# Two-layer graph attention: first turns reordered, transposes of the identity added, late weight splits on GpSimd, shift taken from the score reduction

## Chip, core and metric

One core of a Trainium2 chip runs the whole kernel in one launch. The metric is the device time of that launch in microseconds, the median of several runs. Lower is better.

## What is computed

32 graphs of 256 nodes with 256 features pass through two attention layers with residuals. Each layer reads a LayerNorm with ReLU of its input; the first layer has a second LayerNorm with gamma and beta of its own. Layer 0 has 8 heads, layer 1 has 4, each of 64 columns. The adjacency matrix masks the scores (in layer 0 the diagonal is always allowed).

```python
def L0(x, mask, gamma, beta, w_qkv, w_out, b_out):     # layer 1: 4 heads, no norm of its own
    h = layernorm(x) * gamma + beta
    q, k, v = split(h @ w_qkv.T, 3)                     # 8 heads of 64
    scores = where(mask | eye, q @ k.T * 64 ** -0.5, -1e9)
    return (softmax(scores) @ v) @ w_out.T + b_out

h = maximum(layernorm(x), 0)
x = x + L0(h, adj, ...)
h = maximum(layernorm(x), 0)
x = x + L1(h, adj, ...)
```

## The kernel before, in words

Everything is written out by hand for each engine, with semaphores between them. A graph is a tile of 128 partitions by two row tiles (T = 2) by 256 columns; its features have K = 2 chunks. Matrix products of layer inputs and weights are made in three passes: each operand is split into a high part (`fp32r`, written by ScalarE as a copy) and a low part (the rest, a subtraction), and high x high, high x low and low x high are summed in PSUM (`products`, L777). So each weight needs `weights_high` (ScalarE, L381) and `weights_low` (VectorE, L484) before its first product, and each activation a copy by ScalarE and a subtraction by VectorE.

The loop runs over turns n from -1 to 33, each of three steps, S = 3n, 3n + 1, 3n + 2, and each step handles four heads. Steps 0 and 1 of turn n are the two halves of layer 0 of graph n, step 2 is layer 1 of graph n - 1. The engines work in the order of their own code. On TensorE a step is: `attend(S - 2)` (probabilities times values, L727), `score(S)` (L752, two halves of two heads), some jobs, `turn_probs(S - 1)` (transposes of the probabilities, L769), some jobs. A job is one of: `turn0`, `turn1` (transposes of the normalized input, L849), `qk0`, `qk1` (queries and keys of two heads), `v0`, `v1` (values), `out0`, `out1` (output projections). `JOBS` gives each one of three PSUM banks and the graph it works for: `("qk0", 0)` and `("qk0", 1)` are made a turn ahead, `("qk0", 2)` and `("qk0", 3)` in the turn itself. The first graph's `turn0` and its first two `qk0` jobs run in turn -1.

For each head of a step: VectorE's `take_scores` (L506) adds the mask to the scores in PSUM, writes them to SBUF and keeps each row's maximum in `maxima`; a short operation (`make_shift`, L500) multiplies the maxima by -1/8 into `shift`, one for each head, issued behind the next head's first take. ScalarE's `exps` (L389) makes exp(scores / 8 + shift) and the row sums, VectorE inverts the sums (L520), GpSimd's `normalize` (L301) multiplies, TensorE transposes, and ScalarE's `copy_turned` (L398) brings the result to SBUF.

LayerNorm: VectorE finds the moments (`norm0_x`, `norm0_relu`, `norm1_moments`), GpSimd makes the inverse root (`scale0`, L318 to L328; `scale1`), VectorE applies it (`norm0_apply`, L563, writes `h0`; `norm1_apply`, L578, writes `h1`). `h0` is transposed (`turn0`), scaled by gamma and beta to `h0T` (L606), and split into `h0T_hi` (ScalarE, L415) and `h0T_lo` (VectorE, `h0_low`, L626). `make_mask0` (L635) makes the mask of layer 0 from the adjacency and `off_diagonal`.

Loads are issued by SyncE (SP) in the order of its code: x, then 16 loads for the query and key columns of layer 0 (L252, 64 KB each), the value columns, the adjacency, the other weights. ScalarE's queue issues gamma, beta and the two bias tiles. The splits of the value columns of layer 0 (W0_V), the output weights (WO0_ALL) and both weights of layer 1 (W1_ALL, WO1_ALL) stand in turns 0 and 1, on ScalarE and VectorE.

## Time and profile before

| what | value |
|---|---|
| median of 3 runs | 1143.6 us (1142.96 to 1144.71) |
| profiled execution, its own time | 1142.93 us |
| its span | 1141.2 us |
| mean granted clock of TensorE | 0.994 |
| busy: TensorE, VectorE, ScalarE, GpSimd | 1107.4, 896.2, 819.1, 567.2 us |
| chain of waits: share of TensorE | 95% |

A busy share is an average over the whole span; the kernel has a start, a long stretch of equal turns, and an end, which the windows show apart. Durations of TensorE's matmuls overlap, so their spacing, not their length, tells what a row of them costs. The granted clock is the level at which the chip lets TensorE run: 1.00 is 2.4 GHz, 0.50 is 1.2 GHz.

### The profile page before, as it was taken

Reading aid. Unit: us, or ns where it says so; the run is one execution under the profiler, and the core shown is the slowest. Engines: PE = TensorE matmul, PEld = TensorE weight load, DVE = VectorE, ACT = ScalarE, POOL = GpSimd, SP = SyncE. Lnnn points to the kernel's source line nnn. Section 1 sums busy time; section 2 is a strip of 40 time slices with the busy share of each in tenths; the row PEclk is TensorE's granted clock in tenths of the full one; section 3 lists DMA queues with packets and bytes.
Section 4 is the critical chain, followed back from the end, with each engine's and each line's share of the span. In section 5 each row is a group of like instructions: output and inputs, shape, how many; then the busy total and the mean of one; then the engine's idle time right before and its main releaser. Section 6 shows DMA issues by size and latency. Waiting matters only on the chain.

```text
span 1141.2 us, 28606 instructions
## 1 busy us (share of the span) xinstructions
PE 1107.4 (97%) x9856; PEld 978.5 (86%) x9856; DVE 896.2 (79%) x3432; ACT 819.1 (72%) x2377; POOL 567.2 (50%) x650
## 2 busy tenths in 40 slices
PE   4989999999999999999999999999999999999996
PEld 4779898989898989898989898989898989898974
DVE  5778787888787888787888787888787788887753
ACT  4667776777776867677867677867677867677863
POOL 2354545454545454545454555454555455555442
PEclk9899999999999999999999999999999999999999
DMA  5000111110111110111110111110011110011000
GB/s 164 22 24 4 33 32 34 34 34 4 34 31 34 34 34 7 31 32 34 34 34 10 27 32 34 34 34 13 25 31 34 34 34 13 24 32 34 22 13 20
DMA packets 47886, 34.87 MB, mean 31 GB/s; under 512 B 19584, under 2 KB 46976, under 8 KB 47744
## 3 DMA queue, kind: packets, MB, share of 16 engines
q1 hardware_dynamic: 47168, 32.52, 10.0%
q8 instruction: 81, 1.33, 0.5%
q10 hardware_dynamic: 576, 0.53, 0.2%
q14 instruction: 61, 0.50, 0.1%
HBM read 24.64 MB, written 8.39 MB: 29 GB/s over the span
## 4 chain that ended last, share of the span: by engine, by line
PE 95%; DVE 2%; ACT 2%; DMA 0%; issue 0%; POOL 0%; SPq 0%; POOLq 0%; DVEq 0%
PE jobs L777 48%; PE attended L727 16%; PE head L769 14%; PE head L752 13%; PE jobs L849 3%; ACT probs L389 1%; DMA weights<-in_w 0%; DVE probs L506 0%; DVE weights_lo L484 0%; ACT probsT L398 0%; ACT attn_hi L405 0%; DVE attn_lo L526 0%; POOL probs L301 0%; DVE h L563 0%; DVE qk_lo L589 0%
## 5 line engine op out<-in xcount | busy, mean ns | idle before, releaser
L301 POOL TENSOR_TENSOR probs<-probs,inverse 128x512 f32<-128x512 f32 x384 | 412.0, 1087 | 504.5 <-DVE inverse L520 504.4
L389 ACT ACTIVATE probs<-probs,shift 128x256 f32<-128x256 f32 x768 | 381.0, 500 | 119.8 <-DVE shift L500 119.8
L506 DVE CUSTOM_DVE_ANT_0 probs<-head,mask 128x256 f32<-128x256 f32 x768 | 291.5, 418 | 0.2 <-issue 0.2
L398 ACT ACTIVATE probsT<-head 128x512 f32<-128x512 f32 x384 | 195.6, 592 | 6.6 <-PE head L769 6.4
L727 PE MATMUL attended<-probsT,values 128*64 128x256 f32 x1536 | 188.3, 388 | 0.7 <-ACT probsT L398 0.7
L769 PE MATMUL head<-identity,probs 128*128 128x128 f32 x1536 | 185.5, 274 | 3.5 <-POOL probs L301 3.0
L769 PEld LDWEIGHTS head<-identity,probs 128*128 128x128 f32 x1536 | 172.5, 141 | 9.1 <-POOL probs L301 3.9
L777 PE MATMUL jobs<-h0T_hi,weights_hi 128*128 128x256 f32 x512 | 153.1, 299 | 2.7 <-DVE h0T_lo L626 2.6
L727 PEld LDWEIGHTS attended<-probsT,values 128*64 128x64 f32 x1536 | 102.2, 137 | 55.8 <-issue 2.0
L389 ACT ACTIVATION_READ_ACCUMULATOR probs<-probs,shift 128x1 f32 x768 | 146.9, 191 | 0.0
L777 PE MATMUL jobs<-h0T_lo,weights_hi 128*128 128x256 f32 x512 | 144.6, 282 | 0.0
L777 PE MATMUL jobs<-h0T_hi,weights_lo 128*128 128x256 f32 x512 | 144.4, 282 | 0.0
L752 PE MATMUL head<-qk_hi 64*128 64x256 f32 x768 | 120.1, 309 | 6.7 <-DVE qk_lo L589 6.3
L589 DVE TENSOR_TENSOR qk_lo<-jobs,qk_hi 128x512 fp32r<-128x512 f32 x128 | 87.5, 684 | 48.5 <-ACT qk_hi L419 48.4
L405 ACT ACTIVATE attn_hi<-attended 128x512 fp32r<-128x512 f32 x96 | 57.6, 600 | 85.1 <-PE attended L727 85.1
L777 PE MATMUL jobs<-weights_hi,attn_hi 128*128 128x256 f32 x384 | 108.1, 282 | 2.8 <-DVE attn_lo L526 2.8
L526 DVE TENSOR_TENSOR attn_lo<-attended,attn_hi 128x512 fp32r<-128x512 f32 x96 | 66.4, 692 | 56.5 <-ACT attn_hi L405 54.4
L752 PEld LDWEIGHTS head<-qk_hi 64*128 64x128 f32 x768 | 72.8, 186 | 43.7 <-issue 35.6
L752 PE MATMUL head<-qk_lo,qk_hi 64*128 64x256 f32 x768 | 108.9, 280 | 0.0
L777 PE MATMUL jobs<-weights_hi,attn_lo 128*128 128x256 f32 x384 | 108.4, 282 | 0.0
L752 PE MATMUL head<-qk_hi,qk_lo 64*128 64x256 f32 x768 | 108.4, 279 | 0.0
L777 PE MATMUL jobs<-weights_lo,attn_hi 128*128 128x256 f32 x384 | 108.3, 282 | 0.0
(73 smaller groups left out, 2495.1 us busy)
## 6 DMA issues: line engine op xcount, KB each, us to landing
x_in<-in_x SPq DMA_DIRECT2D x32, 256.0 KB, 3.1
x_again<-in_x SPq DMA_DIRECT2D x32, 256.0 KB, 3.5
out_x<-y SPq DMA_DIRECT2D x32, 256.0 KB, 2.2
adj<-in_adj SPq DMA_DIRECT2D x64, 64.0 KB, 2.5
weights<-in_w SPq DMA_DIRECT2D x16, 64.0 KB, 3.0
weights<-in_w SPq DMA_DIRECT2D x1, 768.0 KB, 6.7
bias_rows<-in_bias ACTq DMA_DIRECT2D x2, 256.0 KB, 4.8
weights<-in_w SPq DMA_DIRECT2D x1, 512.0 KB, 4.6
```

The costliest lines, as they stand in the source:

```text
L301: pool.tensor_tensor(head, head, inverse[:, S % 2, h, :].unsqueeze(2).to_broadcast([P, T, N]), ALU.mult).then_inc(probs_written, 1)
L389: last = act.activation(head, head, ACT.Exp, bias=shift[:, S % 2, h, t:t + 1], scale=SCALE, accum_out=sums[:, S % 2, h, t:t + 1])
L398: act.activation(probsT[:, h, :, :], head_bank[h][:, :].rearrange("p (t n) -> p t n", t=T), ACT.Copy).then_inc(probsT_written, 1)
L405: act.activation(attention_output(S, attn0_hi, attn1_hi), attended[:, :].rearrange("p (q n) -> p q n", q=2), ACT.Copy).then_inc(attn_high, 1)
L506: last = dve.tensor_tensor_reduce(out=probs[:, k, h, t, :], in0=head_bank[h][:, t * N:(t + 1) * N], in1=mask[:, t, :], scale=1.0, scalar=L ...
L526: dve.tensor_tensor(attention_output(S, attn0_lo, attn1_lo), attended[:, :].rearrange("p (q n) -> p q n", q=2), attention_output(S, attn0_ ...
L589: dve.tensor_tensor(qk0_lo[:, p, :], jobs[b][:, :], qk0_hi[:, p, :].bitcast(F32), ALU.subtract).then_inc(job_drained[b], 1)
L727: last = pe.matmul(attended[HEAD * e:HEAD * (e + 1), q * N:(q + 1) * N], v, probsT[:, 2 * q + e, t, :], start=(t == 0), stop=(t == T - 1))
L752: last = pe.matmul(head_bank[2 * q + e][:, t * N:(t + 1) * N], a[rows, t * P:(t + 1) * P], k[rows, N:2 * N], start=(c == 0), stop=(c == 2))
L769: last = pe.transpose(head_bank[h][:, c * N + t * P:c * N + (t + 1) * P], probs[:, S % 2, h, t, c * P:(c + 1) * P], identity[:, :])
L777: last = pe.matmul(out_ap, a(c), b(c), start=(c == 0 and m == 0), stop=(c == chunks - 1 and m == 2))
L849: last = pe.transpose(jobs[b][:, k * N + t * P:k * N + (t + 1) * P], h[:, t, k * P:(k + 1) * P], identity[:, :])
```

## The change

- The shift comes out of `take_scores`: the reduction multiplies by -1/8 and keeps the minimum, which is the shift itself, and writes the scaled and negated scores; `exps` then uses scale -1 and waits for `scores_taken`. `make_shift`, `maxima` and their semaphore are gone.
- TensorE runs 32 transposes of the identity ahead of its first turn and 24 behind the first `turn0` (`warm`), into a bank whose contents nobody reads.
- The low parts of W0_V, WO0_ALL, W1_ALL and WO1_ALL are made by GpSimd: the first two in turn -1 behind `scale0`, the last two at the end of turn 0. Their high parts on ScalarE move to turn -1 (W0_V ahead of `("qk0", 0)`, WO0_ALL ahead of `("qk0", 1)`) and to the end of turn 0 (WO1_ALL); W1_ALL stays.
- In turn -1 VectorE applies the norm ahead of the first weight split. In turn 0 it applies the next graph's norm ahead of `invert(S, 2)` of step 1. The split of `("qk0", 3)` goes forward in turn 0 (behind the second head's exps on ScalarE, behind the second inverse on VectorE) and, on VectorE, in turn 1 (ahead of `norm1_apply`).
- The 16 loads of query and key columns become 8 of 128 KB, and the bias tiles are loaded by SP behind the last weights.

```diff
@@ -15,7 +15,7 @@
 MASKED = -3.0e38
-LOWEST = -3.4e38
+HIGHEST = 3.4e38
@@ -56,6 +56,7 @@
     BANKS = 3
+    WARM = (32, 24)
     SPLIT = ("qk0", "qk1", "turn0", "turn1")
@@ -127,6 +128,7 @@
         W0_V, WO0_ALL, W1_ALL, WO1_ALL = range(4, 8)
+        LATE = [W0_V, WO0_ALL, W1_ALL, WO1_ALL]
         parts = [(pair_columns(w0_raw, p), pair_columns(w0_hi, p), pair_columns(w0_lo, p)) for p in range(PAIRS0)] + [
@@ -174,8 +176,8 @@
         probs = sb("probs", [P, 2, HEADS, T, N])
-        maxima = sb("maxima", [P, 2, HEADS, T])
         shift = sb("shift", [P, 2, HEADS, T])
@@ -202,6 +204,7 @@
         w_low = sem("w_low")
+        w_low_late = sem("w_low_late")
         x_stats = sem("x_stats")
@@ -227,7 +230,6 @@
         scores_taken = sem("scores_taken")
-        shift_written = sem("shift_written")
         exps_written = sem("exps_written")
@@ -246,10 +248,9 @@
             def load_pair(p):
+                raw, loaded = pair_columns(w0_raw, p), pair_columns(w0_in, p)
                 for k in range(K):
-                    for half in range(2):
-                        at = half * INNER0 + p * PAIR
-                        sp.dma_start(w0_raw[:, k, at:at + PAIR], w0_in[:, k, at:at + PAIR]).then_inc(w_loaded[p], 16)
+                    sp.dma_start(raw[:, k], loaded[:, k]).then_inc(w_loaded[p], 16)
@@ -266,6 +267,8 @@
                     sp.dma_start(wo1_raw, wo1.rearrange("(k p) c -> p k c", p=P)).then_inc(w_loaded[WO1_ALL], 16)
+                    sp.dma_start(bias0_rows[:, :, :], bias0.partition_broadcast(P)).then_inc(bias_loaded, 16)
+                    sp.dma_start(bias1_rows[:, :, :], bias1.partition_broadcast(P)).then_inc(bias_loaded, 16)
                 if exists(n):
@@ -292,6 +295,11 @@
+
+            def weights_low(part):
+                raw, hi, lo = parts[part]
+                pool.wait_ge(w_high, part + 1)
+                pool.tensor_tensor(lo, raw, hi.bitcast(F32), ALU.subtract).then_inc(w_low_late, 1)
@@ -359,6 +367,9 @@
                 scale0(n + 1)
+                if n == FIRST_TURN:
+                    weights_low(W0_V)
+                    weights_low(WO0_ALL)
                 normalize(S, 2)
@@ -367,26 +378,27 @@
                 normalize(S, 3)
+                if n == 0:
+                    weights_low(W1_ALL)
+                    weights_low(WO1_ALL)
...
             act.dma_start(beta_col[:, :], beta).then_inc(gamma_beta_loaded, 16)
-            act.dma_start(bias0_rows[:, :, :], bias0.partition_broadcast(P)).then_inc(bias_loaded, 16)
-            act.dma_start(bias1_rows[:, :, :], bias1.partition_broadcast(P)).then_inc(bias_loaded, 16)
...
                 raw, hi, _ = parts[part]
-                act.wait_ge(w_loaded[part], 64 if part in W0_QK else 16)
+                act.wait_ge(w_loaded[part], 16 * K if part in W0_QK else 16)
                 act.activation(hi, raw, ACT.Copy).then_inc(w_high, 1)
...
                     return
-                act.wait_ge(shift_written, HEADS * steps_before(S) + h + 1)
+                act.wait_ge(scores_taken, HEADS * steps_before(S) + h + 1)
                 for t in range(T):
                     head = probs[:, S % 2, h, t, :]
-                    last = act.activation(head, head, ACT.Exp, bias=shift[:, S % 2, h, t:t + 1], scale=SCALE,
+                    last = act.activation(head, head, ACT.Exp, bias=shift[:, S % 2, h, t:t + 1], scale=-1.0,
                                           accum_out=sums[:, S % 2, h, t:t + 1])
@@ -430,20 +442,19 @@
                 S = STEPS * n
-                if n == 0:
-                    weights_high(W0_V)
                 attended_high(S - 2)
...
                 exps(S, 1)
+                if n == 0:
+                    job(n, ("qk0", 3))
                 exps(S, 2)
...
                     copy_turned(S - 1, h)
-                job(n, ("qk0", 3))
+                if n != 0:
+                    job(n, ("qk0", 3))
                 S = STEPS * n + 1
-                if n == 0:
-                    weights_high(WO0_ALL)
                 attended_high(S - 2)
@@ -462,8 +473,6 @@
                     weights_high(W1_ALL)
-                if n == 1:
-                    weights_high(WO1_ALL)
                 attended_high(S - 2)
@@ -472,22 +481,28 @@
                     copy_turned(S - 1, h)
+                if n == FIRST_TURN:
+                    weights_high(W0_V)
                 job(n, ("qk0", 0))
                 exps(S, 3)
+                if n == FIRST_TURN:
+                    weights_high(WO0_ALL)
                 job(n, ("qk0", 1))
+                if n == 0:
+                    weights_high(WO1_ALL)
...
                 raw, hi, lo = parts[part]
-                dve.wait_ge(w_high, [0, 1, 2, 3, 4, 5, 6, 7].index(part) + 1)
+                dve.wait_ge(w_high, part + 1)
                 dve.tensor_tensor(lo, raw, hi.bitcast(F32), ALU.subtract).then_inc(w_low, 1)
...
                     return
-                k, before = S % 2, HEADS * steps_before(S)
+                k = S % 2
                 mask = mask0 if u < 2 else mask1
@@ -495,22 +510,14 @@
-                def make_shift(h):
-                    dve.wait_ge(scores_taken, before + h + 1)
-                    dve.tensor_scalar(shift[:, k, h, :], maxima[:, k, h, :], -SCALE, None, ALU.mult)\
-                       .then_inc(shift_written, 1)
-
...
                             out=probs[:, k, h, t, :], in0=head_bank[h][:, t * N:(t + 1) * N],
-                            in1=mask[:, t, :], scale=1.0, scalar=LOWEST, op0=ALU.add, op1=ALU.max,
-                            accum_out=maxima[:, k, h, t:t + 1])
-                        if t == 0 and h != heads[0]:
-                            make_shift(h - 1)
+                            in1=mask[:, t, :], scale=-SCALE, scalar=HIGHEST, op0=ALU.add, op1=ALU.min,
+                            accum_out=shift[:, k, h, t:t + 1])
                     last.then_inc(scores_taken, 1)
-                make_shift(heads[-1])
@@ -649,14 +656,17 @@
                 invert(S, 1)
+                if n == 0:
+                    job(n, ("qk0", 3))
                 job(n, ("out0", 0))
...
                 invert(S, 2)
-                if n == 0:
-                    weights_low(W0_V)
                 invert(S, 3)
+                if n == 1:
+                    job(n, ("qk0", 3))
                 norm1_apply(n - 1)
-                job(n, ("qk0", 3))
+                if n > 1:
+                    job(n, ("qk0", 3))
                 S = STEPS * n + 1
@@ -668,14 +678,15 @@
                 job(n, ("qk1", 0))
+                if n == 0:
+                    norm0_apply(n + 1)
                 invert(S, 2)
                 job(n, ("qk1", 1))
-                if n == 0:
-                    weights_low(WO0_ALL)
                 S = STEPS * n + 2
+                if n != 0:
+                    norm0_apply(n + 1)
                 if n == FIRST_TURN:
                     weights_low(0)
-                norm0_apply(n + 1)
                 invert(S - 1, 3)
@@ -691,10 +702,6 @@
                 job(n, ("out1", 0))
-                if n == 0:
-                    weights_low(W1_ALL)
-                if n == 1:
-                    weights_low(WO1_ALL)
                 make_mask0(n + 1)
@@ -792,11 +799,11 @@
                     if n == 0:
-                        pe.wait_ge(w_low, W0_V + 1)
+                        pe.wait_ge(w_low_late, LATE.index(W0_V) + 1)
                     pe.wait_ge(h0T_low, n + 1)
...
                     if n == 1:
-                        pe.wait_ge(w_low, W1_ALL + 1)
+                        pe.wait_ge(w_low_late, LATE.index(W1_ALL) + 1)
                     pe.wait_ge(job_drained[JOBS["turn1", 0][0]], drained(n, ("turn1", 0)))
@@ -804,11 +811,11 @@
                     if n == 1:
-                        pe.wait_ge(w_low, WO0_ALL + 1)
+                        pe.wait_ge(w_low_late, LATE.index(WO0_ALL) + 1)
                     pe.wait_ge(attn_low, steps_before(STEPS * (n - 1) + 1) + 1)
...
                     if n == 2:
-                        pe.wait_ge(w_low, WO1_ALL + 1)
+                        pe.wait_ge(w_low_late, LATE.index(WO1_ALL) + 1)
                     pe.wait_ge(attn_low, steps_before(STEPS * (n - 1) + 2) + 1)
@@ -850,7 +857,13 @@
+            def warm(turns):
+
+                for _ in range(turns):
+                    pe.transpose(jobs[BANKS - 1][:, 0:P], identity[:, :], identity[:, :])
+
             pe.wait_ge(constants, 1)
+            warm(WARM[0])
             for n in range(FIRST_TURN, LAST_TURN + 1):
@@ -872,6 +885,8 @@
                 job(n, ("turn0", 0))
+                if n == FIRST_TURN:
+                    warm(WARM[1])
                 job(n, ("v1", 0))
```

How the order of instructions moves. First VectorE in turn -1, from the moments on, before (`jobs0` and `jobs2` are PSUM banks):

```order
L537 BN_AGGR moments<-stats 128x2 x2
L484 TENSOR_TENSOR weights_lo<-weights,weights_hi 128x2x2x128
L563 TENSOR_SCALAR h0<-relu_x,moments,ln_scale 128x256 x2
L484 TENSOR_TENSOR weights_lo<-weights,weights_hi 128x2x2x128
L606 TENSOR_SCALAR h0T<-jobs0,gamma_col,beta_col 128x256 x2
L484 TENSOR_TENSOR weights_lo<-weights,weights_hi 128x2x2x128
L626 TENSOR_TENSOR h0T_lo<-h0T,h0T_hi 128x512
L484 TENSOR_TENSOR weights_lo<-weights,weights_hi 128x2x2x128
L635 SCALAR_TENSOR_TENSOR mask0<-adj0,off_diagonal 128x512
```

and now:

```order
L544 BN_AGGR moments<-stats 128x2 x2
L570 TENSOR_SCALAR h0<-relu_x,moments,ln_scale 128x256 x2
L499 TENSOR_TENSOR weights_lo<-weights,weights_hi 128x2x2x128 x2
L613 TENSOR_SCALAR h0T<-jobs0,gamma_col,beta_col 128x256 x2
L499 TENSOR_TENSOR weights_lo<-weights,weights_hi 128x2x2x128
L633 TENSOR_TENSOR h0T_lo<-h0T,h0T_hi 128x512
L499 TENSOR_TENSOR weights_lo<-weights,weights_hi 128x2x2x128
L642 SCALAR_TENSOR_TENSOR mask0<-adj0,off_diagonal 128x512
```

`h0` has moved ahead of the first weight split, and two of them stand between it and `h0T`.

GpSimd from the inverse root of graph 0 to the end of turn 0, before:

```order
L328 TENSOR_TENSOR ln_scale<-eps_term,minus_half 128x2
L301 TENSOR_TENSOR probs<-probs,inverse 128x512 x4
L338 TENSOR_TENSOR residual0<-x_again,bias0_rows 128x512
L301 TENSOR_TENSOR probs<-probs,inverse 128x512 x2
L318 TENSOR_TENSOR eps_term<-moments,eps_tile 128x2
L321 TENSOR_TENSOR eps_term<-eps_term,eps_tile 128x2
L325 TENSOR_TENSOR eps_term<-eps_term,moments 128x2
L328 TENSOR_TENSOR ln_scale<-eps_term,minus_half 128x2
L301 TENSOR_TENSOR probs<-probs,inverse 128x512 x4
```

and now:

```order
L336 TENSOR_TENSOR ln_scale<-eps_term,minus_half 128x2
L302 TENSOR_TENSOR weights_lo<-weights,weights_hi 128x2x512
L302 TENSOR_TENSOR weights_lo<-weights,weights_hi 128x1024
L309 TENSOR_TENSOR probs<-probs,inverse 128x512 x4
L346 TENSOR_TENSOR residual0<-x_again,bias0_rows 128x512
L309 TENSOR_TENSOR probs<-probs,inverse 128x512 x2
L326 TENSOR_TENSOR eps_term<-moments,eps_tile 128x2
L329 TENSOR_TENSOR eps_term<-eps_term,eps_tile 128x2
L333 TENSOR_TENSOR eps_term<-eps_term,moments 128x2
L336 TENSOR_TENSOR ln_scale<-eps_term,minus_half 128x2
L309 TENSOR_TENSOR probs<-probs,inverse 128x512 x2
L302 TENSOR_TENSOR weights_lo<-weights,weights_hi 128x1536
```

Four splits are new: 1024 columns twice ahead of the first normalize, 1536 and 512 columns behind the last normalize of turn 0.

VectorE in turn 1, from the addition of layer 0's output to `x_mid`, before:

```order
L613 TENSOR_TENSOR x_mid<-jobs2,residual0 128x512
L533 BN_STATS stats<-x_mid 128x6 x2
L537 BN_AGGR moments<-stats 128x2 x2
L520 RECIPROCAL inverse<-sums 128x2 x2
L578 TENSOR_SCALAR h1<-x_mid,moments,ln_scale 128x256 x2
L589 TENSOR_TENSOR qk0_lo<-jobs0,qk0_hi 128x512
```

and now:

```order
L620 TENSOR_TENSOR x_mid<-jobs2,residual0 128x512
L540 BN_STATS stats<-x_mid 128x6 x2
L544 BN_AGGR moments<-stats 128x2 x2
L527 RECIPROCAL inverse<-sums 128x2 x2
L596 TENSOR_TENSOR qk0_lo<-jobs0,qk0_hi 128x512
L585 TENSOR_SCALAR h1<-x_mid,moments,ln_scale 128x256 x2
```

The split of `("qk0", 3)` (bank `jobs0`) now stands ahead of `h1`.

## Rows read from the trace of the kernel before

**Rows 1.** page, part 1: engine, busy us (share of the span), instructions

```profile
PE 1107.4 (97%) x9856; PEld 978.5 (86%) x9856; DVE 896.2 (79%) x3432; ACT 819.1 (72%) x2377; POOL 567.2 (50%) x650
```

**Rows 2.** windows by stage: length, each engine's busy us, granted clock, DMA share, GB/s

```profile
0.00:60.00 60.00, 38.89 (x288) 33.87 (x288) 39.85 (x128) 31.16 (x78) 21.37 (x34) 0.94 0.30 88
60.00:79.00 19.00, 18.13 (x141) 15.50 (x141) 15.03 (x68) 13.38 (x40) 6.38 (x9) 0.91 0.07 19
79.00:1100.00 1021.00, 1021.00 (x9200) 905.80 (x9201) 825.41 (x3179) 755.61 (x2208) 528.01 (x596) 1.00 0.10 28
1100.00:1141.20 41.20, 29.35 (x230) 23.34 (x228) 15.87 (x61) 18.91 (x52) 11.47 (x12) 0.96 0.06 20
```

**Rows 3.** chain of waits, 0 to 62 us: start, us, what

```profile
7.82 0.64 ACT weights_hi L381
9.18 0.66 DVE h L563 x2
11.17 1.01 DVE h0T L606 x2
13.66 5.47 PE jobs L777 x24
37.22 1.12 DVE weights_lo L484
38.35 1.38 DVE h L563 x2
40.88 2.89 PE head L769 x16
43.77 2.85 PE jobs L777 x24
58.53 1.12 DVE h L578
60.31 1.65 PE head L752 x12
```

**Rows 4.** TensorE: timeline with waits in brackets; windows (busy us, granted clock, DMA share, GB/s)

```profile
27.95 0.39 PE L752 MATMUL head<-qk_hi 64*128 64x256 f32 x2 [2.45 <-DVE qk_lo L589]
39.77 1.11 PE L849 MATMUL jobs<-identity,h 128*128 128x128 f32 x4 [2.57 <-DVE h L563]
29.50:32.50 3.00, 3.00 (x9) 0.50 0.00 0
39.80:43.00 3.20, 3.20 (x15) 0.50 0.00 0
57.00:60.30 3.30, 0.00 (x0) 0.98 0.00 0
```

**Rows 5.** timeline, GpSimd: start, us, engine line, operation, out<-in

```profile
7.18 0.71 POOL L328 TENSOR_TENSOR ln_scale<-eps_term,minus_half 128x2 f32<-128x2 f32 x1
```

**Rows 6.** windows, TensorE alone, while the weights load

```profile
4.00:8.00 4.00, 0.00 (x0) 1.00 0.93 263
```

**Rows 7.** timeline, first take of scores and first exp

```profile
20.39 0.41 DVE L506 CUSTOM_DVE_ANT_0 probs<-head,mask 128x256 f32<-128x256 f32 x1
21.62 0.51 ACT L389 ACTIVATE probs<-probs,shift 128x256 f32<-128x256 f32 x1 [0.92 <-DVE shift L500]
```

**Rows 8.** line L635 (min/median/max ns); timeline, GpSimd's residual and ScalarE's W1

```profile
L635 DVE SCALAR_TENSOR_TENSOR mask<-adj,off_diagonal x32: 684/1101/1531, 14.1 to 1070.5; 128x512 bf16<-128x512 uint8 x32
28.99 1.28 POOL L338 TENSOR_TENSOR residual<-x_again,bias_rows 128x512 f32<-128x512 f32 x1
37.87 1.49 ACT L381 ACTIVATE weights_hi<-weights 128x1536 fp32r<-128x1536 f32 x1
```

**Rows 9.** timeline, ScalarE's half of ("qk0", 3), turn 1

```profile
56.07 0.60 ACT L419 ACTIVATE qk_hi<-jobs 128x512 fp32r<-128x512 f32 x1 [0.53 <-PE jobs L777]
```

**Rows 10.** timeline, TensorE, last turns, the wait ahead of it in brackets

```profile
1108.43 0.38 PE L777 MATMUL jobs<-weights_hi,attn_hi 128*128 128x256 f32 x1 [1.42 <-DVE attn_lo L526]
```

**Rows 11.** groups by line, VectorE: busy us, mean ns | idle before

```profile
L500 DVE TENSOR_SCALAR shift<-maxima 128x2 f32<-128x2 f32 x384 | 64.8, 169 | 5.6
```

## Prediction

> **What bounds the kernel now.** The page comes first: TensorE is busy 97% of the span [rows 1]. That is an average over stages with different limits, so the windows by stage come next [rows 2]. From 79 to 1100 us TensorE is busy 1021.00 of 1021.00 us at a granted clock of 1.00: in that stage, about 30 turns of 34.1 us, nothing outside TensorE's own instructions can give time back. TensorE stands still for 21.1 of the first 60 us, 0.9 of the next 19 and 11.9 of the last 41.2. A gain has to come from there. The chain of waits shows what ended last in the first turns [rows 3]: LayerNorm and the weight splits up to the first job at 13.66, that job and its neighbour (24 matmuls in 5.47 us), WO0's split and h0 of graph 1 (37.22, 38.35), and h1 (58.53), behind which the score of 60.31 stands. TensorE's own waits in between are 2.45 us for the split of ("qk0", 3), to 27.95, and 2.57 us for h0, to 39.77 [rows 4].
>
> The clock is read at two places. The chain has 24 job matmuls in 2.85 us from 43.77 on and 24 of the same in 5.47 us from 13.66 on [rows 3]: 0.12 against 0.23 us each, so the first ones ran at about half speed (1.2 GHz against 2.4). The windows show the level itself [rows 4]: 0.50 from 29.5 to 32.5 and from 39.8 to 43.0, behind those two waits; at 43.77 the spacing is that of the full clock again. A transpose costs 3.2/15 = 0.21 us at the low level, half of that at the high one.
>
> **The change, part by part, along the first turns.** Each heading gives the time before, then after.
>
> *First job, 13.66 to 12.3.* h0 no longer stands behind weights_lo(0): it starts at 7.9, when ln_scale is there [rows 5], not at 9.18 [rows 3]. Two weight splits (0.69 each) then stand between h0 (0.7) and h0T instead of one, so h0T starts at about 9.9 against 11.17, 1.3 us earlier; what follows it keeps its length. The 32 added transposes start when the identity is written, at about 2.1, and end between 2.1 + 32 x 0.11 = 5.6 and 2.1 + 32 x 0.21 = 8.8; h0 is there at 8.6, so they cost at most 0.2. The 24 behind "turn0" take 2.6 us at full speed and end at about 12.2: the wait for h0T_low covers them. Without that cover they would cost 2.6. The eight loads instead of sixteen, and 0.5 MB of bias behind the weights instead of beside them, bring the q and k columns earlier: by 263 GB/s [rows 6], x and 1 MB of columns need 5 us from 2.2 on. ScalarE's first split, which waited to 7.82, finds its data at about 5 and the fourth at 7.5, so no split holds up h0T.
>
> *First scores taken, 20.39 to 17.6* [rows 7]. The 24 matmuls of the first two jobs take 2.85 instead of 5.47 (-2.6). Against it stands a new neighbour: GpSimd now splits the value weights (1024 columns) when ScalarE has made their high part, at about 12.5. A two-input operation of 512 columns takes GpSimd 1.28 us [rows 8], so 2.5 for 1024, to 15.3. VectorE's mask0 reads two SBUF operands, and in its 32 runs it took 0.68 us at least, 1.10 in the median, 1.53 at most [rows 8]. I read the longer ones as waiting for a GpSimd instruction to end. mask0 (0.69) is asked for at 12.8, so it runs at 15.3, and the two qk_lo behind it (0.7 each) end at 16.7 and 17.3: the first score starts at 16.7, takes 0.9 and is read at 17.6. If mask0 gets in first, the figure is 16.5; both ends are kept.
>
> *Second score of step 1, 27.95 to 22.7* [rows 4]. The shift is now written by the operation that takes the scores: the first exp starts two takes (0.75 us) after the first take begins instead of 1.23 later [rows 7] (-0.5). The split of ("qk0", 3) stands behind two heads of exps instead of four, and no longer behind the splits of the value weights on ScalarE and VectorE, which lay in this chain. The chain after the first take: takes 0.75, exps of a head 1.0, wait for the job 0.5, split 0.6, exps 1.0, split 0.6, qk_lo 0.7: 5.1 us, against 7.5.
>
> *turn0 of graph 1, 39.77 to 32.0* [rows 3, 4]. The 5.2 us so far; 1.12 for the weights_lo at 37.22 (WO0), which leaves VectorE; 0.65 for h0, which runs in 0.73 instead of 1.38; and 0.8 of the value jobs, which no longer run at the low level (the rest of that is covered by exps and copies): 7.8.
>
> *First qk0 job of graph 1, 43.77 to 38.7: where I expect part to be given back.* Behind h0 (31.9) GpSimd has two normalizes of a little over 1 us, and right behind them, at 34.1, W1: 1536 columns, 3 x 1.28 = 3.8 us, to 37.9. Meanwhile ScalarE's last exps end at 31.4, its high part of W1 (1.49) [rows 8] at 32.8, attn_hi at 33.4, VectorE's attn_lo at 34.1, h0T at 35.1, ScalarE's h0T_hi at 35.7. h0_low, which reads h0T and h0T_hi from SBUF, is asked for then and waits to 37.9; it takes 0.7, and TensorE starts at 38.7. Without that wait it would start at 36.5. Gain here 5.1, or 7.3. TensorE has by then been idle for 4 us, and the waits of 2.45 and 2.57 us were each followed by the low level [rows 4]: about 3.3 us at half speed, 1.7 lost. Left: 3.4.
>
> *Turn 1.* For n = 1 the split of ("qk0", 3) goes ahead of h1. Before, VectorE takes it up when h1 is written (58.53 + 1.12 = 59.65), and the score follows at 60.31 [rows 3]; but ScalarE's half of it is there at 56.07 + 0.60 = 56.67 [rows 9], so now VectorE's 0.7 end at about 57.4 and the score runs at once. turn1 waits for h1 at 59.65 as before and then starts, where it stood behind the score to 60.31 + 1.65 = 61.96: 2.3 us. TensorE's gap is 1.5 instead of over 3.3 (57.0 to 60.3 is empty [rows 4]); one of 1.42 was followed by full speed [rows 10]. That saves another 0.7 of "turn1" and the jobs behind it, and the 0.5 us that TensorE lacks just before 79 goes too: 3.5.
>
> *Steady turns, nothing.* The 384 shift operations (64.8 us) leave VectorE [rows 11]; exps and inverses come 0.5 us earlier. What covers it: TensorE waits for nothing there. Were TensorE not the bound, 2.0 us of VectorE's time a turn would count.
>
> *Last turn.* With no work of later graphs beside them, TensorE waits for exps and inverses there. The exps of the last two steps start 0.5 earlier each (by the same two rows as above, [rows 7]), and the last inverse, which stands behind all four heads' takes, gains as much, since the shifts leave that row. Together 1.0.
>
> **Sum:** 3.4 + 3.5 + 1.0 = 7.9 us of the profiled execution's 1142.93, which gives 1135.0. The median of the runs stands 0.7 above that execution: **1135.7**.
>
> **Rivals.** (a) *mask0 and h0_low are not held up, and no low level follows.* 2.1 + 1.7 more, and up to 0.4 of the first take: gain 11.7 to 12.1, time 1131.7. For it: an operation that arrives first is not held, and these arrival times are worked out to some 0.5 us only. Against it: mask0's median of 1.10 [rows 8], and the 1.5 us by which W1 would have to start later.
>
> (b) *The array stays at the low level through the added transposes.* The 24 then end at about 15.4, the first jobs take 5.5, and the first take comes at 22.0 instead of 17.6: gain 7.9 - 4.4 = 3.5, time 1140.1. Against it: from 39.77 on TensorE ran 20 transposes and nothing else up to 43.77. The level was 0.50 up to 43.0, and the matmuls from 43.77 on ran at the full spacing, so it rose on transposes alone [rows 3, 4]. By the Trainium skill, "TensorE: Matmul & The Clock Gate", section Part 4: PE-mode transpose, transposes do not bring the full clock, since they do not count as activity in the same way. By that rule the added ones would be pure delay and the time 1140.1; the trace disagrees.
>
> (c) *Taking scores with min and a scale of -1/8 costs more than with max and 1.0.* Place: VectorE in the steady turns, where it is busy 825.41 of 1021 us, 27.6 of 34.1 a turn. The shifts that leave give 2.0 a turn; a turn has 24 takes. If VectorE's idle time can't be used, 0.083 us more for each eats the 2.0, and from there on the kernel gets slower; at 0.12 more a turn grows by 0.9, 30 turns by 26, less 7.9: 1162. Against it: the operation multiplied by a constant before too, and its duration should not depend on which.
>
> (d) *The start moves less than it seems:* loads arrive as late as before (first split at 7.8), or a low spell falls into the first two turns again. Gain 1 to 5, time 1139 to 1142.6.
>
> **Chances.** Forecast 0.55, (a) 0.18, (b) 0.08, (d) 0.12 of which half gains no more than 2.3 us, (c) 0.04, other collisions in the steady turns 0.03, which I take as slower. A measurement of this kernel can tell 0.2% (2.3 us) from no change. So faster 0.87, within 0.2% 0.06, slower 0.07. The range holds the forecast, (a) and (b), with 0.4 beyond (a): 1131.3 to 1140.3.
>
> **What would show it.** Right: 24 job matmuls in about 2.85 us from 12.3 on; the first take at 16.5 to 17.6; h0T_low of graph 1 starting when GpSimd's 1536 columns end, and a level of 0.50 behind it; TensorE without a gap from about 71 us on; takes as long as before (0.41 us). Wrong: job matmuls 0.23 us apart at the start (b); longer takes (c); any wait of TensorE between 79 and 1100; a split of weights that waits for its load at 7.8 (d).

## The result, and the profile after

The changed kernel takes 1132.57 us (median of 6 runs, 1130.34 to 1134.07), beside 1144.06 us for the kernel before in the same comparison: a ratio of 0.9900, with a 95% interval of 0.9887 to 0.9912. The profiled executions took 1133.24 us and 1142.93 us: 9.7 us less.

Page of the changed kernel, then windows by stage (length, each engine's busy us, granted clock, DMA share, GB/s):

```profile
PE 1110.3 (98%) x9912; PEld 981.2 (87%) x9912; DVE 854.2 (75%) x3044; ACT 825.1 (73%) x2377; POOL 576.3 (51%) x654
```

```profile
0.00:60.00 60.00, 49.70 (x372) 43.40 (x373) 39.62 (x136) 34.57 (x89) 31.28 (x39) 0.94 0.29 89
60.00:79.00 19.00, 18.94 (x179) 16.19 (x177) 12.29 (x43) 14.87 (x43) 10.27 (x12) 1.00 0.13 36
79.00:1090.00 1011.00, 1011.00 (x9108) 896.59 (x9108) 785.72 (x2808) 755.83 (x2193) 521.97 (x590) 1.00 0.10 28
```

TensorE is full from 79 to 1090 us, as it was before [rows 2]. It idles 10.3 us of the first 60 where it idled 21.1, but 56 of its instructions there are the added transposes, 9.2 us of busy time that does no work (6.55 and 2.62 us in the chain of waits): what was gained is read from the starts of the jobs, not from the idle time. VectorE's busy time fell by 42 us over the kernel [rows 1]; TensorE was full in the steady turns with it and is full without it. The chain of waits of the changed kernel (start, us, what) shows the start:

```profile
12.18 1.68 PE jobs L784 x12
15.95 0.70 DVE qk_lo L596
16.70 0.98 PE head L759 x12
35.37 2.17 DVE h0T_lo L633
37.63 4.60 PE jobs L784 x24
54.09 1.14 DVE h L585
55.27 0.70 PE jobs L856 x4
55.97 4.31 PE jobs L784 x12
60.28 1.75 PE head L776 x16
72.56 2.96 PE jobs L784 x24
```

Beside [rows 3]: the first job starts at 12.18, not 13.66; graph 1's first job (`qk0`) at 37.63, not 43.77; `turn1` at 55.27, not 61.97. Two things came back: `h0T_lo` takes 2.17 us, and two rows of matmuls are stretched, 24 in 4.60 us and 12 of 512 columns in 4.31. The windows give the level there, and for comparison the first two jobs, with the same two jobs of the kernel before as the last line:

```profile
12.18:15.10 2.92, 2.92 (x24) 2.88 (x24) 1.69 (x3) 1.60 (x3) 2.46 (x1) 1.00 1.05 394
38.90:42.00 3.10, 3.10 (x16) 3.04 (x15) 0.69 (x1) 0.60 (x1) 0.00 (x0) 0.50 0.35 103
55.80:59.90 4.10, 4.10 (x14) 3.19 (x13) 3.98 (x21) 2.90 (x9) 1.59 (x2) 0.59 0.00 0
13.70:19.00 5.30, 5.30 (x24) 5.12 (x24) 1.76 (x3) 0.60 (x1) 0.00 (x0) 1.00 1.04 347
```

The last line shows a limit of the granted-clock column: it says 1.00 there too, though the 24 matmuls are 0.23 us apart. At the start the spacing decides, 2.92 us for 24 matmuls against 5.47; behind it column and spacing agree.

The timeline of VectorE and GpSimd shows who held whom:

```profile
12.60 0.68 DVE L642 SCALAR_TENSOR_TENSOR mask<-adj,off_diagonal 128x512 bf16<-128x512 uint8 x1
12.64 5.25 POOL L302 TENSOR_TENSOR weights_lo<-weights,weights_hi 128x1024 fp32r<-128x1024 f32 x2 [4.83 <-ACT weights_hi L393]
33.55 3.44 POOL L302 TENSOR_TENSOR weights_lo<-weights,weights_hi 128x1536 fp32r<-128x1536 f32 x1
35.37 2.16 DVE L633 TENSOR_TENSOR h0T_lo<-h0T,h0T_hi 128x512 fp32r<-128x512 f32 x1 [0.70 <-ACT h0T_hi L427]
```

`mask0` came 0.04 us ahead of GpSimd's first split and took its usual 0.68. `h0T_lo` was asked for in the middle of GpSimd's 1536 columns (33.55 to 36.99) and ended at 37.53, 0.54 us behind their end. Its own work takes 0.69 us (as in the fourth experiment), so it stood still for about 1.5 us.

Where the 9.7 us lie follows from three marks, starts on TensorE: the sixth `attend` (98.09, before 104.59), in the first of the steady turns; the last steady `attend` (1088.63, before 1095.94); and the end of the matmuls (1128.21, before 1137.88). The start gave 6.5 us, the steady turns 0.8 (990.54 against 991.35), the last turns 2.4. The very end, first of the kernel before, then of the changed one (TensorE's timeline):

```profile
1131.49 3.27 PE L727 MATMUL attended<-probsT,values 128*64 128x256 f32 x16
1136.18 0.39 PE L777 MATMUL jobs<-weights_hi,attn_hi 128*128 128x256 f32 x1 [1.42 <-DVE attn_lo L526]
```

```profile
1123.16 1.95 PE L734 MATMUL attended<-probsT,values 128*64 128x256 f32 x16
1126.54 0.38 PE L784 MATMUL jobs<-weights_hi,attn_hi 128*128 128x256 f32 x1 [1.42 <-DVE attn_lo L533]
```

From the last steady `attend` to this last one it is 34.53 us instead of 35.55: 1.0 less. The other 1.3 us are the last `attend` itself, 1.95 instead of 3.27; before, it ran at a low level, and now it did not:

```profile
1131.50:1135.00 3.50, 3.27 (x17) 1.55 (x16) 0.00 (x0) 0.79 (x2) 0.00 (x0) 0.56 0.00 0
```

```profile
1123.00:1125.20 2.20, 2.11 (x19) 1.05 (x16) 0.00 (x0) 0.64 (x2) 0.00 (x0) 1.00 0.03 7
```

### The profile page after: what moved, and what is told of

Read it like the earlier page. It is cut to its first block, busy times and chain, and to the rows that moved or that the text cites. A ratio compares the mean times of both kernels' runs of the same rounds, so it can differ in the third digit from the quotient of the medians.

```text
span 1131.5 us, 28325 instructions
## 1 busy us (share of the span) xinstructions
PE 1110.3 (98%) x9912; PEld 981.2 (87%) x9912; DVE 854.2 (75%) x3044; ACT 825.1 (73%) x2377; POOL 576.3 (51%) x654
## 4 chain that ended last, share of the span: by engine, by line
PE 96%; ACT 2%; DVE 1%; POOL 1%; issue 0%; POOLq 0%
PE jobs L784 48%; PE attended L734 16%; PE head L776 14%; PE head L759 13%; PE jobs L856 3%; PE jobs L863 1%; ACT probs L401 1%; DVE probs L516 0%; DVE attn_lo L533 0%; POOL probs L309 0%; ACT probsT L410 0%; ACT weights_hi L393 0%; ACT attn_hi L417 0%; ACT qk_hi L431 0%; DVE h0T_lo L633 0%
## 5 line engine op out<-in xcount | busy, mean ns | idle before, releaser
L516 DVE CUSTOM_DVE_ANT_0 probs<-head,mask 128x256 f32<-128x256 f32 x768 | 275.7, 419 | 0.2 <-issue 0.2
```

Of the source, the lines that this page charges most:

```text
L516: last = dve.tensor_tensor_reduce(out=probs[:, k, h, t, :], in0=head_bank[h][:, t * N:(t + 1) * N], in1=mask[:, t, :], scale=-SCALE, scala ...
```

## Experiments

Eleven sets of runs, each with a median of 4 to 6 runs and one profile. They ran in three groups, each on one chip and with its own runs of the kernel before: 1142.85 us (first four), 1142.64 (next four), 1142.74 (last three). The changed kernel is in the second group too, and so has two profiles. Its first set stands beside 1144.06 us for the kernel before, 1.2 to 1.4 above the groups: a difference of a microsecond between kernels of different groups is not told by the medians.

### Shift alone, on the kernel before

```
- in1=mask[:, t, :], scale=1.0, scalar=LOWEST, op0=ALU.add, op1=ALU.max, accum_out=maxima[...]
+ in1=mask[:, t, :], scale=-SCALE, scalar=HIGHEST, op0=ALU.add, op1=ALU.min, accum_out=shift[...]
```

> The kernel before with the shift taken from the reduction and nothing else. Theory A (it counts only where TensorE waits for exps): 0.5 us for each of the two last steps and about as much for some steps of the first two turns, 1.5 to 3 us faster than before; VectorE's busy time some 40 us less; no TensorE wait and the same length between 79 and 1100 us. Rival B (VectorE's freed time shortens the steady turns): the 0.8 us by which the steady turns of the changed kernel are shorter come from here, and this kernel shows them too, 3 to 4 us in all. Rival C (it is the whole gain): 10 us or more.

Measured: 1139.84 us, ratio 0.9971 (0.9959 to 0.9982), 3.0 us less. The take costs the same: groups by line, first of the changed kernel, then of the one before:

```profile
L516 DVE CUSTOM_DVE_ANT_0 probs<-head,mask 128x256 f32<-128x256 f32 x768 | 275.7, 419 | 0.2 <-issue 0.2
```

```profile
L506 DVE CUSTOM_DVE_ANT_0 probs<-head,mask 128x256 f32<-128x256 f32 x768 | 291.5, 418 | 0.2 <-issue 0.2
```

The last turns are 2.6 us shorter, with the last `attend` at full level, and the steady ones 0.4. The start keeps 0.2 of 1.05 us that `turn1` had gained (60.92 against 61.97), because behind it the clock stayed low. Windows of this kernel:

```profile
60.00:65.00 5.00, 5.00 (x22) 4.11 (x19) 2.96 (x15) 2.01 (x6) 0.15 (x1) 0.50 0.00 0
```

### The start alone, shift as before

```
- in1=mask[:, t, :], scale=-SCALE, scalar=HIGHEST, op0=ALU.add, op1=ALU.min, accum_out=shift[...]
+ in1=mask[:, t, :], scale=1.0, scalar=LOWEST, op0=ALU.add, op1=ALU.max, accum_out=maxima[...]
+ make_shift(h)
```

> The changed kernel with the old maxima and separate shift operations. Theory A: 8.5 to 10 us faster than before, so 1.5 to 3 us slower than the changed kernel; the last turns as long as before. Rival C: little faster than before.

Measured: 1136.78 us, ratio 0.9951 (0.9939 to 0.9964), 6.1 less. That is less than the 8.5 to 10 expected; the last `attend` takes 3.52 us here, at the low level. The sixth `attend` stands at 98.52, and the last turns are as long as before (42.0 us from the last steady `attend` to the end of the matmuls; before 41.9). So most of the gain is the start's. The shift earns its part in the last turns, and 1.1 to 1.5 us at graph 1's first job (39.09), of which 0.4 to 0.6 are left at the sixth `attend`.

### No transposes of the identity

```
- WARM = (32, 24)
+ WARM = (0, 0)
```

> The changed kernel without both sets of added transposes. Theory A (they bring the clock up ahead of the first jobs): the first job starts at 12.2 as now but its 24 matmuls take about 5.3 us instead of 2.85, turn0 takes 1.1 instead of 0.6; first take 2.5 to 3 us later, the kernel 2 to 3 us slower than the changed one. Rival D (transposes do not bring the clock up): job matmuls spaced 0.12 us here too, same time as the changed kernel or a little less.

Measured: 1136.0 us, ratio 0.9936 (0.9922 to 0.9949). Chain of waits:

```profile
12.38 5.48 PE jobs L784 x24
19.26 0.97 PE head L759 x12
40.18 4.27 PE jobs L784 x24
```

The first 24 matmuls take 5.48 us as before the change [rows 3]; with the transposes they take 2.92 (above). All else is nearly equal up to there: h0 at 7.81, jobs at 12.38. So the added transposes are what puts the jobs at full speed. The first score is 2.6 to 3.0 us later than in the changed kernel's two profiles, graph 1's first job 2.2 to 2.6. The sixth `attend` is 0.9 to 1.1 later only, since part was given back in low spells that fell elsewhere. The median is 3.4 us above the first set of the changed kernel and 1.4 above the second; 2 to 3 were expected.

### W1's split behind h0T_low

```
  if n == 0:
+     pool.wait_ge(h0T_low, 2)
      weights_low(W1_ALL)
```

> The changed kernel with one wait more: GpSimd starts the split of W1 only when h0T_low of graph 1 is written. Theory E (h0T_low, 2.17 us long, waits for GpSimd's 3.4 us instruction, both reading two operands of SBUF): h0T_low 0.69 us long, the first qk0 job of graph 1 at 36.2 instead of 37.6, TensorE's wait there 1.8 instead of 3.3 us and no low level behind it: 1.5 plus 1.5, 3 us faster than the changed kernel. Rival F (h0T_low is long for another reason): 2.17 us here too and the same time. Rival G (the wait goes, but the low level comes anyway): 1.5 us faster.

Measured: 1130.62 us, ratio 0.9893 (0.9879 to 0.9906). Timeline:

```profile
35.52 0.69 DVE L634 TENSOR_TENSOR h0T_lo<-h0T,h0T_hi 128x512 fp32r<-128x512 f32 x1 [0.70 <-ACT h0T_hi L428]
36.29 3.89 POOL L302 TENSOR_TENSOR weights_lo<-weights,weights_hi 128x1536 fp32r<-128x1536 f32 x1 [2.55 <-DVE h0T_lo L634]
12.58 2.89 DVE L643 SCALAR_TENSOR_TENSOR mask<-adj,off_diagonal 128x512 bf16<-128x512 uint8 x1
```

`h0T_lo` is back at 0.69 us, and graph 1's first job starts at 36.31 and has its 24 matmuls in 3.08 us. The order of GpSimd and VectorE alone does this, with the same operations. Now GpSimd is the one that waits: asked for at 36.29 beside VectorE's next `mask0` (36.13 to 36.82), its split takes 3.89 us. The `mask0` of graph 0, here and in most kernels, did come behind GpSimd's split and took 2.89 us. The clock's low spell moved to turn 1 (12 value matmuls in 4.22 us).

### The changed kernel again

No edit; it gives the second profile.

> The changed kernel as it is, beside the three others on one chip. 1130.3 to 1134.1 us as before; the profile shows mask0 of graph 0 either 0.68 or about 2.9 us long, and one or two low levels in the first 60 us.

Measured: 1134.57 us (1132.96 to 1134.88), ratio 0.9929 (0.9917 to 0.9942). Timeline, and the windows of graph 1's first jobs and of the last `attend`:

```profile
12.53 2.57 POOL L302 TENSOR_TENSOR weights_lo<-weights,weights_hi 128x1024 fp32r<-128x1024 f32 x1 [4.57 <-ACT weights_hi L393]
12.75 2.90 DVE L642 SCALAR_TENSOR_TENSOR mask<-adj,off_diagonal 128x512 bf16<-128x512 uint8 x1
35.70 2.15 DVE L633 TENSOR_TENSOR h0T_lo<-h0T,h0T_hi 128x512 fp32r<-128x512 f32 x1 [0.70 <-ACT h0T_hi L427]
```

```profile
37.90:43.00 5.10, 5.04 (x23) 5.08 (x24) 1.25 (x2) 0.60 (x1) 0.00 (x0) 0.50 0.24 67
1123.60:1126.50 2.90, 2.90 (x17) 1.57 (x16) 0.00 (x0) 0.60 (x1) 0.00 (x0) 0.60 0.02 6
```

The first take is now at 17.44, as forecast for a held `mask0`. `h0T_lo` is held as in the first profile. What differs is the low level: all 24 jobs (5.46 us), none in turn 1 (2.80 us), and again in the last `attend`. The same code takes it in other places, and its gain was 11.5 us in one set and 8.1 in the other.

### Turn 1: ("qk0", 3) behind h1 again

```
- if n == 1:
-     job(n, ("qk0", 3))
  norm1_apply(n - 1)
- if n > 1:
+ if n > 0:
      job(n, ("qk0", 3))
```

> The changed kernel with the split of (qk0, 3) behind norm1_apply in turn 1 too, as before the change. Theory A (the score of step 4 waited for that split, which stood behind h1): TensorE waits about 3.3 us there again and turn1 stands behind the score: 2.3 us lost, 2 to 3 us slower than the changed kernel. Rival H (another wait takes its place, since turn1 waits for h1 anyway): under 1 us slower.

Measured: 1136.7 us, ratio 0.9951 (0.9938 to 0.9963), 2.1 more than the changed kernel in the same group. Chain of waits:

```profile
54.24 1.13 DVE h L585
55.37 0.61 DVE qk_lo L596
56.03 1.65 PE head L757 x9
57.67 1.04 PE jobs L854 x4
```

`turn1` stands behind the score again: 2.3 us after the end of h1 (55.37), where it follows h1 at once in the changed kernel.

### Late splits back on ScalarE and VectorE

The four high parts on ScalarE and the four low parts on VectorE in the places that they had before; all else as changed. The core of it:

```
- if n == FIRST_TURN:            # GpSimd
-     weights_low(W0_V)
-     weights_low(WO0_ALL)
+ if n == 0:                     # VectorE, behind invert(S, 2)
+     weights_low(W0_V)
```

> The changed kernel with the high and low parts of W0_V, WO0, W1 and WO1 where they were: low parts on VectorE in turns 0 and 1, high parts on ScalarE in turns 0 and 1. Theory A: h0T_low of graph 1 takes 0.69 us and mask0 0.68, TensorE's wait of 3.3 us shrinks, but VectorE's 1.2 and 1.1 us stand ahead of takes and inverses of turn 0: the two nearly cancel, from 1 us faster to 1.5 us slower than the changed kernel. Rival I (moving the splits off VectorE was the gain): 3 us slower or more.

Measured: 1129.79 us (1128.96 to 1130.59), ratio 0.9892 (0.9876 to 0.9907): 4.8 us less than the changed kernel in the same group, and the lowest median of all. Between 1 us less and 1.5 more was expected. VectorE pays little for the splits, since 1024 columns take 1.21 us there instead of 2.4 to 2.6, and 1536 take 1.75 instead of 3.44, in time that TensorE doesn't wait for:

```profile
35.55 0.69 DVE L627 TENSOR_TENSOR h0T_lo<-h0T,h0T_hi 128x512 fp32r<-128x512 f32 x1 [0.70 <-ACT h0T_hi L421]
36.16 1.75 DVE L493 TENSOR_TENSOR weights_lo<-weights,weights_hi 128x1536 fp32r<-128x1536 f32 x1
```

```profile
12.18:80.00 67.82, 61.31 (x533) 52.79 (x533) 52.98 (x183) 49.26 (x142) 32.53 (x35) 1.00 0.16 48
```

Graph 1's first job starts at 36.34, and no low level is recorded from the first job to 80 us. h0 of graph 1 starts at 30.92 and the first `attend` at 28.59, where the changed kernel's two profiles have 30.66 and 30.99, 28.40 and 28.74. So what the start gained up to there came from the order of the operations, and not from GpSimd's taking the splits.

### Both of GpSimd's splits behind VectorE's operations

The edit of the fourth experiment, and:

```
  if n == FIRST_TURN:
+     pool.wait_ge(mask0_written, 1)
      weights_low(W0_V)
```

> The kernel of run e4 (W1 split behind h0T_low of graph 1) with the split of W0_V behind mask0 of graph 0 as well. Theory E: mask0 0.68 us in every execution and the first take at 16.5 instead of 17.6; up to 1 us faster than e4, 2 to 3 us faster than the changed kernel. Rival J (the split of W0_V now comes late for the value jobs): TensorE waits for weights_lo ahead of v0.

Measured: 1131.0 us, ratio 0.9898 (0.9884 to 0.9911). `mask0` 0.68, first take at 16.60, `h0T_lo` 0.69 at 35.40. Holding `mask0` had made the first take 0.8 later, but `h0T_lo` only 0.12 (35.52 in the fourth experiment): the rest is absorbed between. TensorE's value jobs, from 23.11 on, don't wait for the later split. The time is no lower than the fourth experiment's, and the chain of waits shows the low level behind the gap of graph 1's first job, which `h0T_lo` no longer lengthens:

```profile
36.20 4.51 PE jobs L786 x24
```

The gap ahead of these jobs was 1.87 us, and the fourth experiment had full speed behind 1.86.

### The loads as before

```
- sp.dma_start(raw[:, k], loaded[:, k]).then_inc(w_loaded[p], 16)        # 8 loads of 128 KB
+ for half in range(2): sp.dma_start(w0_raw[:, k, at:at + PAIR], ...)    # 16 of 64 KB; bias tiles on ScalarE's queue
```

> Undoes one part of the change: the query and key columns come in 16 loads of 64 KB again, and the bias tiles on ScalarE's queue beside them. If the loads earn part of the gain, ScalarE's weight splits wait for their data to about 7.8 us as before, the fourth ends about a microsecond later than now, VectorE's splits stand late between h0 and h0T_lo, and the first jobs start 0.5 to 1.5 us after the changed kernel's 12.2: 1133.5 to 1136. If they do not matter (rival), the first jobs start within 0.2 us of it and the time is that of the changed kernel, 1132 to 1134.5.

Measured: 1135.14 us (1133.95 to 1135.78), ratio 0.9931 (0.9918 to 0.9943). ScalarE's timeline, here and then in the tenth kernel, which has the new loads:

```profile
7.52 0.63 ACT L394 ACTIVATE weights_hi<-weights 128x512 fp32r<-128x512 f32 x1 [3.48 <-DMA weights<-in_w]
10.53 0.63 ACT L394 ACTIVATE weights_hi<-weights 128x512 fp32r<-128x512 f32 x1 [0.57 <-DMA weights<-in_w]
```

```profile
5.41 0.63 ACT L393 ACTIVATE weights_hi<-weights 128x512 fp32r<-128x512 f32 x1 [2.36 <-DMA weights<-in_w]
8.40 0.63 ACT L393 ACTIVATE weights_hi<-weights 128x512 fp32r<-128x512 f32 x1 [0.30 <-DMA weights<-in_w]
```

The first and the fourth split come 2.1 us earlier with the new loads. Yet h0 is at 7.89 with the old ones, and `h0T_lo` at 11.72 instead of 11.39: only 0.3 us of it reach the first job (12.51). That lies between the two expectations (0.5 to 1.5 us, or within 0.2), nearer the second. The median is 0.3 us above the highest run of the changed kernel's second set (1132.96 to 1134.88) and inside the range of the first expectation, but how much of that is the clock's the medians don't tell: at the sixth `attend`, 98.22, the kernel is 0.1 to 0.3 behind the changed one. `mask0` now waits for the adjacency matrix, to 13.66, which delays no one: the first `qk_lo` is at 14.87.

### h0 behind the first weight split again

```
+ if n == FIRST_TURN:
+     weights_low(0)
  if n != 0:
      norm0_apply(n + 1)
- if n == FIRST_TURN:
-     weights_low(0)
```

> Undoes one part: in turn -1 h0 stands behind the first weight split again. By my theory of the first step h0, h0T and h0T_lo come 0.6 to 1.3 us later, first jobs at 12.8 to 13.5, and the kernel takes 0.5 to 1.3 us more than the changed one. Rival: ln_scale sets h0's start (7.85) and the split, whose data is now there early, ends before it; then nothing moves.

Measured: 1133.83 us (1133.46 to 1134.64), ratio 0.9920 (0.9906 to 0.9933). VectorE's timeline:

```profile
6.67 0.66 DVE L499 TENSOR_TENSOR weights_lo<-weights,weights_hi 128x512 fp32r<-128x512 f32 x1
8.21 0.74 DVE L570 TENSOR_SCALAR h<-relu_x,moments,ln_scale 128x256 f32<-128x256 f32 x2 [0.88 <-POOL ln_scale L336]
11.47 0.69 DVE L633 TENSOR_TENSOR h0T_lo<-h0T,h0T_hi 128x512 fp32r<-128x512 f32 x1
```

The split runs at 6.67, in VectorE's wait for `ln_scale`, and `h0T_lo` moves by 0.08 us. The rival of the expectation holds.

### The gap ahead of graph 1's first job filled

```
  turn_probs(S - 1)
+ if n == 0:
+     warm(24)
  job(n, ("qk0", 0))
```

> The changed kernel with 24 more transposes of the identity ahead of graph 1's first qk0 job, in the gap of 3.3 us in which TensorE waits for h0T_lo. At full level they take 2.6 us and fit the gap. If the low level behind that gap is what loses 1.7 to 2.5 us there, the 24 matmuls of the two jobs now take 2.85 to 3.1 us instead of 4.5 to 5.5, the low level is gone, and the time is 1 to 2.5 us below the changed kernel's: 1130.5 to 1132. Rival: the low level only moves on to turn 1 or the last turns, and the time stays within 0.7 us of the changed kernel's.

Measured: 1132.24 us (1130.58 to 1132.69), ratio 0.9904 (0.9890 to 0.9917). Chain of waits:

```profile
34.44 2.62 PE jobs L863 x24
37.80 3.05 PE jobs L784 x24
54.55 2.82 PE jobs L784 x12
```

In place the effect is clear: behind the same hold (job at 37.80) the 24 matmuls take 3.05 us instead of 4.60 or 5.46, and no low level follows in turn 1. In the time it is not: the median is 0.3 us under one set of the changed kernel and 2.3 under the other. Three of its four runs still had a mean clock of 0.997 or 0.998, so a low spell remained in them, and only profiled executions show where.

### The low level, sorted out

A run's mean granted clock tells how much low level it had, so runs with the same clock can be compared, over all groups:

| kernel | at 1.000 | at 0.998 | at 0.997 | at 0.995 |
|---|---|---|---|---|
| changed | 1130.34 | 1131.83, 1131.90 | 1132.96, 1133.24, 1133.33 | 1134.07 to 1134.88 (5 runs) |
| gap filled | 1130.58 | 1132.18, 1132.29 | 1132.69 | |
| W1 behind h0T_low | 1129.16 | 1130.53, 1130.71 | | 1133.16 |
| both behind | 1128.94 | 1130.48 | 1131.52, 1132.04 | |
| late splits back | 1128.96, 1129.09 | 1130.50, 1130.59 | | |

At the same clock the late splits cost 1.3 us on GpSimd beside VectorE, about the delay of the first job of graph 1 (37.63 against 36.34), and ordering them behind wins it back. Within one group the table has one such comparison, at 0.997: the changed kernel's 1132.96 against 1131.52 and 1132.04. The rest of the 4.8 us between the medians is the clock: the changed kernel, with 3.3 us of waiting ahead of that job, kept the full level in 1 of 11 runs, and the kernel with the splits back in 2 of 4. That a longer wait makes the low level likelier is argued from this and from the profiles, not shown: behind the held `h0T_lo`, with a gap of 3.3 us, the jobs ran at the low level in all seven profiles that have it unfilled, and at full speed in the one in which it was filled; behind the shorter gaps of the other three (1.86 and 1.87 us, and 0.88 behind smaller waits) they ran at the low level in one.

## Why the prediction was right, and where it missed

It said 1135.7 us (1131.3 to 1140.3), faster with 0.87. Measured: 1132.57, and 1134.57 in a second set. Both lie in the range, below the forecast by 3.1 and 1.1.

*First job, 12.3:* 12.18. h0 at 7.9 (7.85) and h0T at 9.9 (9.70) were right, but the reason was told as if both parts, the order and the loads, were needed. Either alone does nearly all of it: with the old loads the job loses 0.3 us, with the old order 0.1, because a split whose weights are there early fits into the wait for `ln_scale`.

*Transposes and the clock, rival (b):* refuted. The jobs ran at 1.00 behind them and in 5.48 us without them. The rule of the Trainium skill that the prediction weighed ("TensorE: Matmul & The Clock Gate", Part 4: PE-mode transpose) does not hold for these transposes; the measurement decides.

*First take, 17.6 with a hold, 16.5 without:* both occur. The chip's order of arrival decides, by 0.04 us in the first profile (16.56) and by 0.2 the other way in the second (17.44). GpSimd's 1024 columns took 2.6 us against 2.5 worked out. Its worth was overrated: about 0.1 us is left of it at `h0T_lo`.

*Second score of step 1, 22.7:* 22.15 and 22.50 in the two profiles.

*turn0 of graph 1, 32.0:* 31.45. The size is right, but two of its terms were put down to the wrong part of the change. The 1.12 us for WO0's split were to come from its leaving VectorE, and the second score from the value weights' splits leaving too; with all of them back on VectorE (seventh experiment) the second score starts at 22.13 and h0 of graph 1 between its two starts in the changed kernel. It is enough that the split of `("qk0", 3)` and h0 stand ahead of them. *First job of graph 1, 38.7, held by W1's split, with a low level of 1.7 us behind:* 37.63, held as described, and 24 matmuls in 4.60 instead of 2.85, which is 1.7. GpSimd took 3.44 us for 1536 columns, not 3.8. At the `attend` behind these jobs 4.4 us of gain were left (42.16 against 46.55); forecast 3.4.

*Turn 1, +3.5:* the step that failed. Its first term was right: `turn1` gained 2.3 us more than `attend` had (6.7 against 4.4), and undoing it cost 2.1. So was the last: 0.65 us by 98, forecast 0.5. The middle one, full speed behind a gap of 1.5 because [rows 10] had such a gap without a fall, was not: the gap was 1.28, the level fell to 0.59, and 0.85 us were lost (from `turn1` to the head transposes 5.01 instead of 4.16) where 0.7 were to be gained. The second profile had the same gap (1.27) and full speed. One row was no rule: a gap of that length goes either way.

*Steady turns, 0:* TensorE waits for nothing, as said, and the 64.8 us of shift operations that left VectorE are worth nothing there. 0.8 us are gained all the same, 0.4 to 0.8 in every changed kernel, the one with the shift alone and the one without it among them. There is one profile of the kernel before, so how much of it is that execution's own stays open.

*Last turns, 1.0:* 1.0, and 1.3 more because the last `attend` ran at full level. In the four profiles below that have it at the low level, the stretch ahead of it is 34.9 to 35.0 us, 0.6 less than before and not 1.0. That the kernel before had it at 0.56 stood in its trace and was not read. The eleven profiles with the new shift have 39.3 to 39.6 us (seven) or 41.0 to 41.1 (four, the low level in the last `attend`) from the last steady `attend` to the end of the matmuls; without it, two profiles, it was 41.9 and 42.0. The shift thus earns 0.8 to 1.0 us there at the low level; whether it also makes the full level likelier, two profiles can't tell.

*Rivals:* (c) is refuted by the take's 419 ns against 418. (d) is refuted for the loads (no split waits to 7.8) and true of the clock: low spells of 3 to 7 us each fall into the first turns in every profile here but two (late splits back, gap filled). Rival (a), neither operation held, is what the eighth experiment made as far as the holds go: 1131.0, forecast 1131.7. Its second condition, no low level behind, was not met in the profile (24 matmuls in 4.51 us), so the nearness is in part chance. What no rival named is that the move to GpSimd could as a whole be a loss.

*The sum:* the profiles differ by 9.7 us where 7.9 were forecast. The steps miss it by 1.0 up to graph 1's jobs, -1.4 in turn 1, 0.8 in the steady turns and 1.3 at the last `attend`. The median was taken to stand 0.7 us above the profiled execution and stood 0.7 below it, which is another 1.3 of the 3.1. That the second set comes within 1.1 of the forecast is luck: its low spells fell elsewhere.

## What to carry to other kernels

Work moved to an idle GpSimd is not free where VectorE has two-input SBUF operations beside it that are on the chain: order the long operation behind them, or leave it where it takes half the time. At this kernel's start, transposes of a constant brought TensorE to the full clock and cost nothing, since they ended before the wait did. Before a stage with gaps is costed to half a microsecond, profile it twice: runs of this one kernel at mean clocks of 1.000 and 0.995 lie up to 4.5 us apart.

## What the runs showed of the hardware

- 128 x 128 fp32 transposes alone brought TensorE to its full clock: behind 56 of them and the 4 of `turn0` the jobs stand 0.12 us apart, without them 0.23. The granted-clock column says 1.00 in both cases, so at the start of a kernel the spacing has to be read.
- VectorE's operation with two SBUF inputs, asked for while GpSimd ran a two-input subtraction, ended 0.5 to 0.6 us behind it: 2.16 instead of 0.69, 2.90 instead of 0.68. The other way round GpSimd's operation waits: 1536 columns took 3.44 us, and 3.89 when asked for at 36.29, while `mask0` ran from 36.13 to 36.82.
- GpSimd needs 2.4 to 2.6 us for 1024 columns of fp32 subtraction and 3.4 for 1536, VectorE 1.21 and 1.75.
- Two executions of the same instructions had the low level in different places: 38.9 to 42 and 55.8 to 59.9 us in one, 37.9 to 43 and in the last `attend` in the other.
